# Where the small matmuls, the maxima and the values stand in a step of fused attention

## The diff under test

The step's order on TensorE becomes: one maximum, first scores pair, one maximum, the small matmuls of `before_pv`, one maximum, second scores pair, one maximum, `pv` of the step before, the small matmuls of `after_pv`. A scores pair begins with the half of the array that the maximum in front of it does not use, so the exponentials of a pair come in the other order. ScalarE copies the values' bank at the start of step 1, in front of `copy_mrow`, and no longer at the end of step 0; VectorE takes the row sums and the normalisation behind the second maximum of a step and no longer behind the third.

```diff
--- before.py
+++ after.py
@@ -831,7 +831,7 @@
                         residual(b - 1, t, y_sb)
                     if i == 2:
                         y_stats(b - 1, t, y_sb)
-                if (g, kc) in TOKENS_AT and i == 2:
+                if (g, kc) in TOKENS_AT and i == 1:
                     t = TOKENS_AT[g, kc]
                     if t == 0:
                         dve.wait_ge(sm["max_used"], MAXES * (s + 2) + 4 * kc + i + 1)
@@ -1049,7 +1049,8 @@
                 act.wait_ge(sm["score_ok"], MAXES * s + i + 1)
                 if j == 0 and QB * s + kc >= 2:
                     act.wait_ge(sm["pv_ok"], QB * s + kc - 1)
-                A.activation(probs[:, GRP * (kc % 2) + j, :], ps[:, exp_bank(s, i), :], ACT.Exp, scale=SCALE)\
+                head = j + 1 - 2 * (j % 2)
+                A.activation(probs[:, GRP * (kc % 2) + head, :], ps[:, exp_bank(s, i), :], ACT.Exp, scale=SCALE)\
                  .then_inc(sm["exp_ok"], 1)
 
             def copy_pv(s, g, b=None):
@@ -1107,6 +1108,8 @@
                 for g in range(NG):
                     s = NG * b + g
                     for kc in range(QB):
+                        if kc == 1 and not (first and g == 0):
+                            copy_pv(s - 1, (g - 1) % NG, None if first else b)
                         if kc == 1 and not (last and g == NG - 1):
                             act.wait_ge(mrow_in[g], MROWS * (b + 1))
                             copy_mrow(s + 1)
@@ -1133,8 +1136,6 @@
                                 later_his(b)
                             if (g, kc) == (3, 3):
                                 later_mids(b)
-                        if kc == 0 and not (first and g == 0):
-                            copy_pv(s - 1, (g - 1) % NG, None if first else b)
                         if not first and (g, kc) == (3, 2):
                             gate_exp(b - 1)
 
@@ -1240,8 +1241,8 @@
             def scores(s, kc, j):
                 b, g = s // NG, s % NG
                 keys = slice(P * kc, P * (kc + 1))
-                for half in range(2):
-                    i = GRP * kc + 2 * j + half
+                for half in (1, 0):
+                    i = GRP * kc + 2 * j + 1 - half
                     r = slice(HALF * half, HALF * (half + 1))
                     if MAXES * s + i >= EXP_BANKS:
                         pe.wait_ge(sm["exp_ok"], MAXES * s + i - EXP_BANKS + 1)
@@ -1421,17 +1422,17 @@
                         pe.wait_ge(loaded[(g + 2) % NG], LOAD * (b + (g + 2) // NG + 1))
                     for kc in range(QB):
                         ahead(s + 2, 4 * kc)
+                        scores(s, kc, 0)
+                        ahead(s + 2, 4 * kc + 1)
                         before_pv(b, g, kc, first, last, later)
-                        ahead(s + 2, 4 * kc + 1)
-                        scores(s, kc, 0)
                         ahead(s + 2, 4 * kc + 2)
+                        scores(s, kc, 1)
+                        ahead(s + 2, 4 * kc + 3)
                         if kc > 0:
                             pv(s, g, kc - 1)
                         elif not (first and g == 0):
                             pv(s - 1, (g - 1) % NG, QB - 1)
                         after_pv(b, g, kc, first, last, later)
-                        ahead(s + 2, 4 * kc + 3)
-                        scores(s, kc, 1)
 
             for v in range(2):
                 pe.wait_ge(loaded[v], LOAD)
```

## The program it belongs to

```python
zn = layernorm(z) * ln_w + ln_b                    # (8, 512, 128)
q, k, v = split(zn @ W_qkv)                        # 16 heads of 8
scores = einsum('bhqd,bhkd->bhqk', q, k) / sqrt(8)
attn = softmax(scores)
msa = einsum('bhqk,bhkd->bhqd', attn, v)
x = layernorm(z + z + msa @ W_proj)                # (8, 512, 128)
pb = softmax(x @ gate_w);  e = argmax(pb)
out = layernorm(x + pb[e] * (gelu(x @ w1[e]) @ w2[e]))
```

## Where the time went without the edit

| | us |
|---|---|
| median of three runs | 703.18 (699.54 to 703.56) |
| the profiled execution | 699.05, its span 697.1 |
| TensorE matmuls, busy | 517.4 (74%) |
| VectorE, busy | 452.1 (65%) |
| ScalarE, busy | 407.6 (58%) |
| GpSimd, busy | 263.6 (38%) |
| 480 single or double maxima on VectorE | 309.0 busy, 146.4 idle in front |
| 512 exponentials on ScalarE | 277.8 busy, 195.2 idle in front |

### One profiled run, no edit

One profiled execution on the slowest core, in us unless ns is written; L12 is line 12 of the kernel. 1 busy time (PEld: TensorE's weight loads), 2 busy tenths in 40 slices (PEclk: granted clock), 3 DMA queues, 4 the chain that ended last, 5 costly groups with the idle time before them and its releaser, 6 DMA issues.

```text
span 697.1 us, 11886 instructions
## 1 busy us (share of the span) xinstructions
PE 517.4 (74%) x3769; PEld 217.2 (31%) x3770; DVE 452.1 (65%) x1068; ACT 407.6 (58%) x918; POOL 263.6 (38%) x534
## 2 busy tenths in 40 slices
PE   3449988777778787878787878787786871799970
PEld 1202222222222222222222222222222131799970
DVE  7688887666766676668656765777686025377760
ACT  2307786566656665666566656765665650488860
POOL 6302222332633362346034603420340305057774
PEclk9858999999999999999999999999999996799995
DMA  5552149210511061106111611151110001122210
GB/s 141 154 180 87 42 165 280 74 43 14 179 53 35 22 188 36 32 32 182 32 32 32 182 32 32 54 161 32 31 47 2 2 1 58 47 54 60 59 45 13
DMA packets 48657, 51.35 MB, mean 74 GB/s; under 512 B 8174, under 2 KB 36305, under 8 KB 48604
## 3 DMA queue, kind: packets, MB, share of 16 engines
q1 hardware_dynamic: 45756, 46.19, 22.7%
q0 software_dynamic: 2272, 4.24, 1.8%
q10 hardware_dynamic: 576, 0.27, 0.1%
HBM read 28.64 MB, written 22.00 MB: 73 GB/s over the span
## 4 chain that ended last, share of the span: by engine, by line
PE 44%; ACT 18%; DVE 12%; issue 9%; POOL 8%; DMA 5%; SPq 2%; POOLq 0%; DVEq 0%; ACTq 0%
ACT probs L1052 12%; PE ps L1268 10%; PE ps L1230 9%; DVE negm L736 7%; PE ps L1248 6%; PE ps L1258 3%; DMA out<-oT,out_number 2%; ACT oT L1059 2%; PE ps L1300 2%; PE ps L1283 2%; PE ps L1342 2%; PE ps L1486 2%; POOL routed L575 2%; PE ps L1295 1%; PE ps L1495 1%
## 5 line engine op out<-in xcount | busy, mean ns | idle before, releaser
L736 DVE TENSOR_REDUCE negm<-ps 128x1 f32<-128x512 f32 x480 | 309.0, 685 | 146.4 <-PE ps L1230 144.0
L1052 ACT ACTIVATE probs<-ps 128x512 f32<-128x512 f32 x512 | 277.8, 595 | 195.2 <-PE ps L1258 194.5
L1230 PE MATMUL ps<-ks,qs 64*128 64x512 bf16 x512 | 188.8, 399 | 17.3 <-DMA ks<-k_rows 9.6
L1248 PE MATMUL ps<-qs,ks 64*128 64x512 bf16 x512 | 158.3, 386 | 9.5 <-ACT probs L1052 9.5
L1258 PE MATMUL ps<-q_low,k_low 64*128 64x512 bf16 x512 | 150.0, 381 | 0.0
L1268 PE MATMUL ps<-probs,vs 128*32 128x512 f32 x1024 | 137.8, 611 | 2.8 <-ACT oT L1059 1.7
L1230 PEld LDWEIGHTS ps<-ks,qs 64*128 64x128 bf16 x512 | 46.6, 95 | 102.5 <-DVE negm L736 60.4
L536 POOL CAST negm_p<-negm 128x16 bf16<-128x16 f32 x32 | 6.2, 195 | 180.2 <-DVE negm L736 159.9
L1162 ACT ACTIVATE rest<-ps,probs 128x128 f32<-128x128 f32 x156 | 44.8, 380 | 13.5 <-PE ps L1486 13.3
L1258 PEld LDWEIGHTS ps<-q_low,k_low 64*128 64x128 bf16 x512 | 44.6, 95 | 24.7 <-issue 0.7
L1486 PE MATMUL ps<-rest,probs 128*128 128x128 f32 x312 | 43.2, 283 | 0.6 <-ACT rest L1155 0.6
(11 more groups left out here) (176 smaller groups left out, 611.3 us busy)
## 6 DMA issues: line engine op xcount, KB each, us to landing
qs<-q_rows SPq DMA_DIRECT2D x64, 128.0 KB
ks<-k_rows SPq DMA_DIRECT2D x64, 128.0 KB
q_rows<-parts SPq DMA_DIRECT2D x14, 384.0 KB, 3.2
k_rows<-parts SPq DMA_DIRECT2D x14, 384.0 KB, 5.0
probs<-routed SPq DMA_DIRECT2D x39, 65.0 KB, 1.8
x_sb<-z SPq DMA_DIRECT2D x8, 256.0 KB, 5.5
w_sb<-w SPq DMA_DIRECT2D x1, 2048.0 KB, 9.7
q_rows<-parts SPq DMA_DIRECT2D x7, 256.0 KB, 3.9
```

The costliest lines, as they stand in the source:

```text
L736: V.tensor_reduce(negm[:, v % 2, i % 2, i // (2 * QB), i // 2 % QB:i // 2 % QB + 1], ps[:, max_bank(v, i), :], AX.X, ALU.max, negate=True) ...
L1052: A.activation(probs[:, GRP * (kc % 2) + j, :], ps[:, exp_bank(s, i), :], ACT.Exp, scale=SCALE)\
L1230: T.matmul(ps[:, bank, :], qs[r, g, j, P * qb:P * (qb + 1)], ks[r, g, j, :], start=True, stop=True).then_inc(sm["max_ok"], 1)
L1248: T.matmul(ps[:, exp_bank(s, i), :], ks[r, g, j, keys], qs[r, g, j, :], start=True, stop=False)
```

## Expected

The engines' order, not one engine's work, was taken to bound the seven batches with small work. Three waits gave 48 us, unlisted waits about 8, less 2 to 4 returned: about -54 us, so 649 us, range 628 to 670.

## Measured

Faster: a run takes 12.0% less time than it did.

The changed kernel takes 617.65 us (median of 4 runs, 615.96 to 618.16) where the kernel before takes 701.68 us (median of 4 runs on the same chip): a ratio of 0.8799, 95% interval 0.8763 to 0.8835. That is 84 us less. The two profiled executions, from which all rows come, have spans of 697.1 and 616.2 us, 81 us apart.

A forecast was written before the change was run, and what follows sets the result against it.

The forecast's parts named there:

- its three named waits: TensorE's waits before small matmuls: maxima's rows 41.5 us to about 9, residual 17.3 to about 9, one-hot 9.9 to about 3.
- The reason given for the terms: A scores block and two maxima (about 0.75 us) newly between releaser and small matmul; values matmuls between small product's copy and project.
- the wait for the maxima's rows: Small matmuls waiting for ScalarE's copy, behind two exponentials and the values' bank copy: 41.5 us, forecast to shrink to about 9.
- the way to 705 us: ScalarE's values' bank copy waits for values matmuls, delaying both scores banks; about 705 us; within 1% 0.04, slower 0.02.
- The steps with a residual: Small matmuls waiting for VectorE's residual, queued behind two maxima: 17.3 us, 1.2 each, forecast to shrink to about 9.
- the one-hot rows: Small matmuls waiting for the one-hot rows: 9.9 us, forecast to shrink to about 3.
- the 8 for waits that its rows left out: Waits of later batches' transposes and values, not in the profile rows: about 8 us more gain.
- return 2 to 4 us: Loss set against the gain: two scores blocks closer together, with exponentials between, give back 2 to 4 us.

## Afterwards

### Why the prediction was right in its direction and wrong in its size

The prediction added up -54 us (649 us, range 628 to 670) from the waits of TensorE that the profile lists; measured were -84 us (617.65). The step that failed is that sum: the steps that held its three named waits became shorter by 48.5 us (rows' copy), 18.4 (residual) and 13.1 (router), where it had 32, 8 and 7, and the list from which it was taken doesn't hold the whole gain. The reason given for the terms, more work of TensorE put between question and answer, was wrong too. The direction was right.

The main cause of the 84 us: **in the kernel before, ScalarE's and VectorE's answers to small matmuls stood in their in-order lists behind the work of one more scores pair (two exponentials, 1.08 us) or one more maximum (0.65 us), and TensorE waited for them.** It is shown by a kernel that keeps TensorE's list of before and only moves those small operations earlier by that much (two of VectorE's by two maxima): it takes 618.13 us, the changed kernel 617.65, the kernel before 704.58 and 701.68 beside them. ScalarE's operations alone bring 64 us (640.33), VectorE's the other 22.

The Trainium skill, page "TensorE: Matmul & The Clock Gate", section "Architectural detail: the array is 16× 32×32, not 1× 128×128", states that ScalarE and VectorE are strict first-in, first-out. This case's traces agree: the rows' copy, asked for by a matmul that was out at 342.19 us, started at 344.21 behind two exponentials and another copy.

**That order and not work bounds the kernel, and that the wait for the maxima's rows is the largest piece: right.** That wait fell from 41.5 us to 0.2. Moving the one copy on ScalarE in the old kernel took it away, too, and gave 31 us (673.54 us); less than 41.5, since the copy of the values' bank, still late, became the next wait (10.1 us, at most 1.5 us each), and since TensorE's clock fell to half in five batches of that run's profile, which cost about 1.2 us each time (11.6 to 11.8 us for the router's two steps in place of 10.53).

**That the change puts a scores block and two maxima between the answer and the matmul that waits for it, and the values between the small product's copy and its projection: wrong.** All of these lay there before the change, too. Around a whole step TensorE's order is the same circle; what moved is the point in it at which the other engines have their exponentials and maxima. After the change the rows' copy (289.44 us) runs while TensorE does the same pair as before, but that pair's exponentials come behind it (289.92).

**That ScalarE newly copies the values' bank and the rows ahead of the exponentials, and the way to 705 us built on it: wrong.** The diff moves the line from the end of step 0 to the start of step 1, which is the same place in ScalarE's list, and no instruction of ScalarE was put in front of an exponential. What did come closer are the values matmuls: TensorE now makes them just before ScalarE wants to copy their bank. ScalarE waits for them 3.4 us in all, 13 times, at most 1.2 us (105 to 510 us), where before it was once, 1.2 us. The danger was there, but small.

**The terms of the sum, -54 us, were mis-sized, nearly all to the small side.** A step here is the time from the start of one block of values matmuls to the next, and the batches are the seven that carry small work. In the fourth batch, with the sum over all seven behind it:

- The four steps with the rows' copy became shorter by 1.15, 1.59, 2.27 and 1.65 us, 6.66 together; 48.5 us in the seven batches. The prediction had 32, having left 9 us of wait where 0.2 remained.
- The steps with a residual became shorter by 0.82, 0.79, 0.21 and 0.82, 2.64 together; 18.4 us in the seven. The prediction had 8. The wait that the list shows was halved as forecast (17.3 to 8.9 us: one maximum in front of the residual on VectorE and not two), but there is more in such a step: from the start of the values matmuls to the projection's matmul it is 1.20 us before (337.49 to 338.69) and 1.00 after (294.97 to 295.97). The waits of matmuls don't show this, since the values are counted busy until their modelled end.
- The two steps of the router became shorter by 1.13 and 0.92; 13.1 us in the seven. The prediction had 7 for the one-hot rows, where 5 came, and a share of the 8 for waits that its rows left out.
- One step became longer by 0.18 us, and the steps with tokens kept their 3.09. In the second batch of the kernel, the first of the seven, one step with tokens took 7.75 us in place of 4.14: a load came 3.1 us late, and behind that stop the clock stood at 0.50 for some 3 us.

With 2.6 us from the first batch these sums make 78 of the 81 us between the two profiled spans. Two falls of the clock in the steps of the kernel before, near 368 and 546 us, hold about 2.4 of them.

The sum of the listed waits fell by 66 us (106 to 40 in the stretches with small work, 115 to 590 us before and 105 to 510 us after), against 81 between the profiled spans. The first batch and the first step behind it, outside the stretches, gave another 4.3 us (53.26 to 49.01 between values matmuls). So a forecast from that list had to fall short by some 10 us even with every term right. Part of these 10 are the projections above; which instructions hold the rest is open.

**That scores blocks now stand closer together and return 2 to 4 us: wrong in its reason.** The gaps between the pairs hold the same work as before, small matmuls in one and values in the other. The waits for the exponentials went only from 6.6 to 7.9 us. What close blocks cost was seen in two other kernels: with the small matmuls in front of the step and the values at its end, and with both in the middle, the two pairs of a step had only two maxima between them and waited 30.9 and 29.8 us for exponentials, and the times were 700.32 and 673.08 us.

**The order of the array's halves** gives no gain over the kernel before, whose order alternated them as well. But it belongs to the new places of the maxima: with the old order of halves the changed kernel took 636.28 us, and 14 of the 18 us more lie in its steps behind the first.

### What to carry to other kernels

When an engine waits for a small answer of another engine, look in the answering engine's list for what stands between the question and the answer; moving the answer in front of bulk work that is not ready yet may cost little and here gave 86 us with no matmul moved. Write one step of each engine's order as a circle before reading a reorder: a shift of all blocks may change nothing on the engine that was edited and everything in how it meets the others. Keep work that doesn't need the scores in both gaps between scores pairs: the two kernels that put it all into one gap took 700.32 and 673.08 us. Compare the lengths of single steps as well as the list of waits: here the list held 66 us of a gain of 81.

### What the runs showed of the hardware

A matmul on 64 rows whose predecessor uses the other half of the array starts beside it. With neighbours on different halves, a scores matmul began 0.21 us behind the first of the two maxima in front of it; with neighbours on the same half it was 0.43 us. A step without small work, where this happens twice, took 2.83 us against 3.26. The Trainium skill, page "TensorE: Matmul & The Clock Gate", section "The mechanism", states that matmuls on different row groups overlap while matmuls stay in program order. The traces here agree with both, and the 0.43 us show what the order in the list is worth.

Many steps repeat to 0.02 us from batch to batch (3.86, 3.85, 3.86 us for the same step in three batches of the changed kernel), while whole executions differ more (615.96 to 618.16 us for the changed kernel, 697.46 to 708.99 for the kernel before). So lengths of steps tell two kernels apart better than whole times. Not all steps repeat: the first one with a projection took 3.00 to 4.08 us in the changed kernel.

TensorE's granted clock fell to 0.50, the 1.2 GHz level, for a few us after stops of 1.04 us (router), 1.80 us (the rows' copy) and 3.07 us (a late load). The same eight small matmuls took 1.16 us at full clock and 1.96 us when it fell during them. But in the kernel before, the same stop of up to 1.04 us stands in five batches and the clock fell behind one of them, so the stop alone doesn't decide it. Of the kernel before, the executions with a mean clock of 0.925 to 0.928 took 704.27 to 708.99 us, and the one beside them with 0.943 took 697.46.
